# A conditioned transformer block on one core: q and k turned by one transposing DMA a sequence instead of by TensorE and DVE

## The edit

- A DMA that transposes on the way takes `stack[p]` (128 x 2048 bf16, 512 KB) to all of `qkT[u]`, one a sequence, issued by SyncE two steps ahead (`turn`). The sixteen transposes (`front_T`) and the two copies (`evacuate_T`) are gone, with the waits on them; the stack is free for the next sequence but one when its DMA has landed.
- The transposed maxima move from the banks of x and of q, k, v to the bank that the transposes used, so waits between these fall away.
- On TensorE the matmuls of the mask and of the scores by query now follow each other directly; the transposes of the maxima come before or after the pair, and other pieces are reordered on all engines. On SyncE the small DMAs of the maxima come first, then the gate's row, then `turn`.
- The loads of the MLP's weights are issued after the first step's DMAs instead of at the start.

```diff
-        B_XT, B_QKV, B_QKT, B_CTX = 0, 1, 2, 7
+        B_XT, B_QKV, B_M, B_CTX = 0, 1, 2, 7
         S_BANK = (3, 4)
         ST_BANK = (5, 6)
         H_BANK = (2, 3, 4, 2, 3)
 
-        m_slot = [bank[k][:, 448:512].bitcast(BF16) for k in (B_XT, B_QKV)]
+        m_slot = [bank[B_M][:, 64 * h:64 * h + 64].bitcast(BF16) for h in range(2)]
...
-            sp.dma_start(w1[:, :], W1[0:KA, :]).then_inc(s["w1_in"], 16)
...
+            def load_mlp():
+
+                sp.dma_start(w1[:, :], W1[0:KA, :]).then_inc(s["w1_in"], 16)
...
+            def turn(i, u):
+
+                b, p = 4 * i + u, u % 2
+                sp.wait_ge(s["stack_ready"], b + 1)
+                if due(4 * b - 12):
+                    sp.wait_ge(s["st_done"], 4 * b - 12)
+                sp.nop(nofuse=True)
+                sp.dma_start_transpose(out=qkT[u][:, :, :, :].rearrange("p w j t -> p (w j) t"), in_=stack[p][:, :])\
+                    .then_inc(s[f"turned{p}"], 16)
...
             def step(i, u, behind, more):
+                if behind >= 1 and more >= -1:
+                    place_maxima(*later(i, u, -1), 1)
                 if behind >= 2:
                     load_gate(*later(i, u, -2))
-                if behind >= 1 and more >= -1:
-                    place_maxima(*later(i, u, -1), 1)
                 if behind == 0:
                     sp.wait_ge(s["gates_ev"], 1)
                     sp.dma_start(gates_dram.rearrange("b (n d) -> b n d", n=2), gates[:, :, :]).then_inc(s["gates_out"], 16)
                 if more >= 0:
                     place_maxima(i, u, 0)
+                if more >= 2:
+                    turn(*later(i, u, 2))
+                if behind == 0:
+                    load_mlp()
                 if behind == 1:
                     sp.wait_ge(s["gates_out"], 16)
 
+            turn(0, 0)
+            turn(0, 1)
             sequences(sp, step)
...
             def step(i, u, behind, more):
                 if behind >= 3:
                     add_attention(*later(i, u, -3))
-                if behind >= 1 and more >= -1:
-                    select(*later(i, u, -1), 0, 0)
                 if more >= 0:
                     maxima_parts(i, u, 0)
                 if behind >= 1 and more >= -1:
+                    select(*later(i, u, -1), 0, 0)
                     select(*later(i, u, -1), 0, 1)
                 if more >= 2:
                     split(*later(i, u, 2))
+                if more >= 0:
+                    maxima_parts(i, u, 1)
                 if more >= 5:
                     repeat1(*later(i, u, 5))
                 if behind >= 1 and more >= -1:
                     select(*later(i, u, -1), 1, 0)
-                if more >= 0:
-                    maxima_parts(i, u, 1)
-                if behind >= 1 and more >= -1:
                     select(*later(i, u, -1), 1, 1)
...
                 b, p = 4 * i + u, u % 2
                 act.wait_ge(s["qkv_done"], b + 1)
                 if due(b - 1):
-                    act.wait_ge(s["kT_done"], b - 1)
+                    act.wait_ge(s[f"turned{p}"], 16 * (2 * i + u // 2))
                 for w in range(2):
                     src = bank[B_QKV][:, w * D:(w + 1) * D].rearrange("p (h d) -> p h d", h=H)
...
                 if more >= 3:
                     scale_y(*later(i, u, 3))
                 if behind >= 1 and more >= -1:
+                    exponentials(*later(i, u, -1), 0, 0)
                     evacuate_mT(*later(i, u, -1), 1)
-                    exponentials(*later(i, u, -1), 0, 0)
                     exponentials(*later(i, u, -1), 0, 1)
                 if more >= 2:
...
 
-            def evacuate_T(i, u, w):
-                b, p = 4 * i + u, u % 2
-                dve.wait_ge(s[("qT_done", "kT_done")[w]], b + 1)
-                if due(4 * b - 12):
-                    dve.wait_ge(s["st_done"], 4 * b - 12)
-                v.tensor_copy(qkT[u][:, w, :, :], bank[B_QKT][:, :].bitcast(BF16)
-                              .rearrange("p (j t) -> p j t", t=128)).then_inc(s[("qTev", "kTev")[w]], 1)
...
             residuals(0, 1)
-            evacuate_T(0, 0, 0)
             scale_y(0, 2)
             first_statistics(2, GROUPS[2], GROUPS[2] + 4)
-            evacuate_T(0, 0, 1)
             normalize(4, 0, "t_ready", "xT_done")
             first_statistics(2, GROUPS[2] + 4, GROUPS[3])
...
             def step(i, u, behind, more):
                 if behind >= 3:
                     gate_attention(*later(i, u, -3))
-                if behind >= 4:
-                    statistics(*later(i, u, -4))
                 if more == -2:
                     scale_y2(0, 0)
                 if more >= 0:
...
                     scale_y(*later(i, u, 3))
                 if more >= 2:
                     residuals(*later(i, u, 2))
-                if more >= 1:
-                    evacuate_T(*later(i, u, 1), 0)
                 if behind >= 2:
                     invert_sums(*later(i, u, -2))
                     divide(*later(i, u, -2))
...
                     w1_low_tail()
                 if behind == 0:
                     first_statistics(3, GROUPS[3], GROUPS[3] + 8)
+                if behind >= 4:
+                    statistics(*later(i, u, -4))
                 if more >= 0:
                     maxima(i, u, 1)
-                if more >= 1:
-                    evacuate_T(*later(i, u, 1), 1)
                 if behind == 0:
                     first_statistics(3, GROUPS[3] + 8, NB)
                     dve.wait_ge(s["stats"], 6)
...
                 pe.wait_ge(s["t_repeated"], b + 1)
                 if due(b):
                     pe.wait_ge(s["yT_ready"], b)
-                if due(2 * b - 7):
-                    pe.wait_ge(s["mT_ev"], 2 * b - 7)
                 transpose_y(bank[B_XT], tn[p]).then_inc(s["xT_done"], 1)
...
                     pe.wait_ge(s["resid_ready"], b)
-                if due(2 * b - 4):
-                    pe.wait_ge(s["mT_ev"], 2 * b - 4)
                 dst = bank[B_QKV][:, 0:3 * D]
...
 
-            def front_T(i, u, w):
-
-                b, p = 4 * i + u, u % 2
-                if w == 0:
-                    pe.wait_ge(s["stack_ready"], b + 1)
-                    if due(b):
-                        pe.wait_ge(s["kTev"], b)
-                else:
-                    pe.wait_ge(s["qTev"], b + 1)
-                dst = bank[B_QKT][:, :].bitcast(BF16)
-                for j in range(HH):
-                    src = stack[p][:, (w * H + 2 * j) * HS:(w * H + 2 * j + 2) * HS]
-                    last = tr(dst[:, j * 128:(j + 1) * 128], src, identb[:, :])
-                last.then_inc(s[("qT_done", "kT_done")[w]], 1)
-
             def operand(u, w, head, rows):
                 r = 64 * (head % 2)
                 return qkT[u][r:r + rows, w, head // 2, :]
 
                 b, p = 4 * i + u, u % 2
                 if h == 0:
-                    pe.wait_ge(s["kTev"], b + 1)
+                    pe.wait_ge(s[f"turned{p}"], 16 * (2 * i + u // 2 + 1))
                 for c in range(HH // 2):
                     for n, k in enumerate(S_BANK):
                         head = h * HH + 2 * c + n
 
                 b, p = 4 * i + u, u % 2
                 pe.wait_ge(s["mm_ready"], 2 * b + h + 1)
-                if h == 0:
-
-                    pe.wait_ge(s["yT_ready"], min(b + 4, NB) if isinstance(b, int) else b + 4)
-                else:
-
-                    pe.wait_ge(s["resid_ready"], min(b + 3, NB) if isinstance(b, int) else b + 3)
-                    if isinstance(b, int) and b == NB - 2:
-                        pe.wait_ge(s["scale_ev1"], 1)
-                    if isinstance(b, int) and b == NB - 1:
-                        pe.wait_ge(s["shift_placed1"], 1)
+                if due(2 * b + h):
+                    pe.wait_ge(s["mT_ev"], 2 * b + h)
                 tr(m_slot[h], mm[h][:, :], identb[:, :]).then_inc(s["mT_done"], 1)
 
             def scores_by_key(i, u, h):
             front_qkv(0, 1)
             front_x(0, 2)
             pe.wait_ge(s["vconsts"], 2)
-            front_T(0, 0, 0)
-            front_T(0, 0, 1)
             front_x(0, 3)
             pe.wait_ge(s["mask_ready"], 1)
             pe.wait_ge(s["wp_in"], 48)
                 one, two = later(i, u, -1), later(i, u, -2)
                 if more >= 0:
                     mask_scores(i, u, 0)
-                if behind >= 1 and more >= -1:
-                    transpose_m(*one, 1)
-                if more >= 0:
                     scores_by_query(i, u, 0)
                 if behind >= 1 and more >= -1:
                     scores_by_key(*one, 0)
+                    transpose_m(*one, 1)
                 if more >= 2:
                     front_qkv(*later(i, u, 2))
                 if more == 1:
                     second_modulation()
+                if more == 0:
+                    shift_weights(0)
+                if more == -1:
+                    shift_weights(1)
                 if behind >= 2:
```

(36 more changed lines are left out.)

## What the kernel has to compute

```python
mod = silu(c) @ Wa + ba
sh_msa, sc_msa, g_msa, sh_mlp, sc_mlp, g_mlp = jnp.split(mod, 6, axis=1)
x = x + g_msa[:, None, :] * _attn(_modulate(_ln(x), sh_msa, sc_msa), Wq, Wk, Wv, Wp, bp)
x = x + g_mlp[:, None, :] * _mlp(_modulate(_ln(x), sh_mlp, sc_mlp), W1, b1, W2, b2)

def _attn(x, Wq, Wk, Wv, Wp, bp):        # q, k, v: [b, 16, 128, 9]
    scores = jnp.einsum('bhqd,bhkd->bhqk', q, k) / np.sqrt(HD)
    scores = jnp.where(jnp.triu(jnp.ones((t, t), bool), k=1), -jnp.inf, scores)
    w = jax.nn.softmax(scores, axis=-1)
    ctx = jnp.einsum('bhqk,bhkd->bhqd', w, v).transpose(0, 2, 1, 3).reshape(b, t, d)
    return ctx @ Wp + bp

def _mlp(x, W1, b1, W2, b2):
    return silu(x @ W1 + b1) @ W2 + b2
```

## The kernel as it stood

| | |
|---|---|
| median of 3 runs | 363.91 us (363.47 to 364.35) |
| profiled execution, its own time | 362.06 us |
| profiled execution, span of the profile | 360.3 us |
| granted TensorE clock, mean | 0.972 |
| PE busy | 328.9 us (91%) |
| DVE busy | 246.4 us (68%) |
| ACT busy | 236.1 us (66%) |
| POOL busy | 210.5 us (58%) |

### Profiler output for the unedited kernel

How to read it: one execution, slowest core, us unless ns; L and a number is a source line. 1 busy time by engine, 2 the same in 40 slices (tenths; PEclk the granted TensorE clock), 3 DMA queues, 4 the chain that set the end, 5 groups by cost and what they waited for, 6 DMA issues and landing times.

```text
span 360.3 us, 13129 instructions
## 1 busy us (share of the span) xinstructions
PE 328.9 (91%) x4086; PEld 253.4 (70%) x4086; DVE 246.4 (68%) x665; ACT 236.1 (66%) x611; POOL 210.5 (58%) x524
## 2 busy tenths in 40 slices
PE   5748599999999999999999999988689799999996
PEld 3234367676777677777777776765459699999996
DVE  5459598788788788788788888867446435434531
ACT  4133577787777877877878877744357466776672
POOL 6333377787787778778778778775314523223222
PEclk9999599999999999999999999999869999999999
DMA  3910000001000000000000000100001232332232
GB/s 86 318 41 7 0 12 19 12 16 15 12 9 14 13 9 13 15 9 11 16 9 13 18 13 15 17 11 11 15 5 25 60 55 45 64 65 41 58 66 49
DMA packets 21681, 11.75 MB, mean 33 GB/s; under 512 B 3488, under 2 KB 21331, under 8 KB 21652
## 3 DMA queue, kind: packets, MB, share of 16 engines
q1 hardware_dynamic: 21652, 11.39, 14.8%
HBM read 8.73 MB, written 2.40 MB: 31 GB/s over the span
## 4 chain that ended last, share of the span: by engine, by line
PE 76%; DVE 9%; ACT 5%; POOL 4%; issue 3%; SPq 1%; DMA 1%; ACTq 0%; POOLq 0%; DVEq 0%
PE bank L1352 10%; PE bank L1199 9%; PE bank L1120 7%; PE bank L1148 5%; PE bank L1136 5%; PE bank L1220 4%; PE bank L1179 4%; PE bank L1099 3%; PE bank L1208 3%; PE bank L1337 3%; PE bank L1340 2%; PE bank L1339 2%; PE bank L1338 2%; PE bank L1077 2%; PE bank L1221 2%
## 5 line engine op out<-in xcount | busy, mean ns | idle before, releaser
L422 POOL TENSOR_SCALAR_AFFINE_SELECT P<-P 128x512 f32<-128x512 f32 x128 | 81.2, 635 | 33.0 <-ACT P L609 32.9
L826 DVE TENSOR_REDUCE mx<-bank 128x4 f32<-128x512 f32 x128 | 82.1, 683 | 6.0 <-PE bank L1148 4.5
L609 ACT ACTIVATE P<-bank 128x512 f32<-128x512 f32 x128 | 72.6, 594 | 16.0 <-PE bank L1179 15.9
L699 ACT ACTIVATE hT<-bank,b1c 128x256 f32<-128x256 f32 (+1 forms) x80 | 36.6, 473 | 30.0 <-PE bank L1340 29.9
L835 DVE COPY qkT<-bank 128x1024 bf16<-128x1024 bf16 x64 | 43.6, 681 | 4.0 <-PE bank L1120 4.0
L1120 PE MATMUL bank<-identb,stack 128*128 128x128 bf16 x512 | 40.9, 225 | 1.9 <-POOL stack L413 1.1
L1352 PE MATMUL bank<-w,hT 128*128 128x144 f32 (+1 forms) x320 | 42.0, 286 | 0.0
L600 ACT COPY mT<-bank 16x128 bf16<-16x128 bf16 x64 | 16.2, 254 | 38.8 <-PE bank L1167 38.8
L386 POOL COPY tn<-tn 128x32 f32<-128x32 f32 x64 | 13.4, 212 | 47.8 <-DVE tn L789 47.0
L1352 PEld LDWEIGHTS bank<-w,hT 128*128 128x128 f32 (+1 forms) x320 | 40.2, 190 | 0.0
L1120 PEld LDWEIGHTS bank<-identb,stack 128*128 128x128 bf16 x512 | 32.6, 100 | 9.8 <-issue 8.3
(11 more groups left out here) (161 smaller groups left out, 763.2 us busy)
## 6 DMA issues: line engine op xcount, KB each, us to landing
bcg<-gates SPq DMA_DIRECT2D x64, 72.0 KB, 2.9
out<-xr SPq DMA_DIRECT2D x15, 144.0 KB, 2.7
qkT<-mT SPq DMA_DIRECT2D x128, 2.0 KB
xr<-in_x SPq DMA_DIRECT2D x1, 1152.0 KB, 7.3
xr<-in_x SPq DMA_DIRECT2D x1, 576.0 KB, 5.0
w<-in_L_cond_W SPq DMA_DIRECT2D x2, 288.0 KB
xr<-in_x SPq DMA_DIRECT2D x1, 432.0 KB, 3.6
wa_a<-in_L_cond_Wa SPq DMA_DIRECT2D x1, 288.0 KB
```

The lines of the kernel that those rows point to most:

```text
L422: g.affine_select(out=part, in_=part, compare_op=ALU.is_ge, fill=0.0, base=0, pattern=[[0, HH // 2], [1, 128]], channel_multiplier=-1).the ...
L609: a.activation(P[p][h][:, n * HH // 2:(n + 1) * HH // 2, :], bank[ST_BANK[n]][:, :].rearrange("p (h t) -> p h t", t=128), ACT.Exp, scale=S ...
L699: a.activation(hT[q][0:n, c, :], bank[H_BANK[c]][0:n, 0:256], ACT.Silu, bias=b1c[0:n, c:c + 1]).then_inc(s["silu_done"], 1)
L826: v.tensor_reduce(mx[:, h, n * HH // 2:(n + 1) * HH // 2], bank[k][:, :].rearrange("p (h t) -> p h t", t=128), AX.X, ALU.max)\
```

## Measured

Run time went up by 5.8%.

The changed kernel takes 385.61 us (median; 382.45 to 389.07) against 363.69 us before: slower, by a ratio of 1.0578 (95% interval 1.0497 to 1.0659). The profiled execution has a span of 380.7 us, 20.4 us more than before.

A forecast was written before the change was run, and what follows sets the result against it. The prediction took TensorE's chain of waits to bound the attention: 364 us before, less 20 us from about 30 shorter steps, plus 3 us at the start, gives 347 us, range 338 to 390.

The forecast's parts named there:

- TensorE sets the pace, and 1.00 us a sequence leaves its chain: Attention: TensorE carries the chain of waits, 6.86 us; losing sixteen transposes (1.00 us a sequence) leaves it needing 5.86 us.
- I take 6.2 us a step: Attention step, with some waits on other engines showing on TensorE: 6.2 us, over about 30 steps a gain of 20 us.
- the 0.66 us forecast: Attention: predicted saving per step, from 6.86 us to 6.2 us, for about 30 steps in full flow.
- the DMA path (398 us): Attention: late maxima or turned operands let the DMA path set an 8 us step, about 398 us; slower overall had chance 0.36.
- The first two sequences wait for a DMA; I charge 3 us: Start: the first two sequences wait for a 512 KB DMA instead of for TensorE; an estimated loss of 3 us.
- The transposing DMA holds SyncE or the queue: Attention: the DMA delays maxima or turned operands; at 8 us a step about 398 us; slower overall had chance 0.36.

## Looking back

### Why the prediction was wrong

**The main cause of the loss.** The kernel became slower, 385.61 us (384.52 without its slowest run, from which the differences below are taken) in place of 363.69 us, because the new order of work closes a chain of waits, not because of the transposing DMA. TensorE turns the context back, then computes the second half of the scores by key; ScalarE must run an exponential on those scores before it copies the turned context; TensorE's projection waits for that copy. With the copy put ahead of that exponential on ScalarE, and nothing else changed, the kernel took 352.75 us and the step fell from 7.13 to 6.32 us. With the scores put ahead of the turning on TensorE instead, as they stood before the change, it took 353.61 us.

**"TensorE sets the pace, and 1.00 us a sequence leaves its chain": right in size, not enough.** TensorE did lose the work. But with the transposes gone in the order of before, the step was still 6.86 us, the same as with them, and the kernel took 371.17 us: a loop over ScalarE, TensorE and GpSimd was about as long. I read this so that the loop lay hidden under TensorE's full queue, and the transposes filled waits that the other engines made anyway; no run shows it directly.

**"I take 6.2 us a step": the step that failed.** It was worked out from busy times (5.6, 5.3 and 5.2 us of the other engines in 6.86), with 0.34 us added to TensorE's own 5.86 us for waits. These waits came to 7.13 - 5.86 = 1.27 us in a regular step. Busy times say nothing of the order in which engines with fixed orders hand work to each other. The changed kernel ran at 7.13 us a step with no engine full: TensorE, the busiest, had 16.46 us of work in 20 us. The diff showed one half of the fault, the scores moved behind the turning on TensorE. The other half, an exponential ahead of the copy on ScalarE, stood in the kernel before already, where TensorE's weight loads waited 0.3 us at most for the copy (100 to 240 us). The prediction did not follow these two lists against each other. With the one swap a step took 6.32 us, 6.38 on average over 26 steps in place of 6.81 before: 0.43 us of the 0.66 us forecast were free to be gained.

**The range holds the time by luck.** 385.61 us lies within 338 to 390 us, but the only way to a time so far above the forecast that the prediction priced was the DMA path (398 us), and that was not the cause.

**The clock was left out.** In four of 26 steps of the changed kernel TensorE's granted clock fell to the lower of its levels, 1.2 GHz in place of 2.4, for about 3 us, and each of these steps took 1.5 us more. With 13 useless transposes a sequence put into TensorE's two longest waits, the mean clock from 80 to 250 us went from 0.96 to 1.00 and the kernel took 376.61 us, 7.9 us less. The Trainium skill, "TensorE: Matmul & The Clock Gate", section "What's actually happening", says that the clock is throttled by default and that activity releases it. The run with the 13 transposes agrees: TensorE was busy for 160.99 in place of 142.33 of 170 us, and the falls were gone. What tips the clock here stays open: with the DMA in the old order TensorE was busy for 127.07 of 150 us without a fall, in the changed kernel for 126.08 us with them.

**"The first two sequences wait for a DMA; I charge 3 us": 4.6 us, mostly from another part of the change.** TensorE waited 2.66 us for the first transposing DMA, but the first scores came only 1.1 us later than before (28.97 in place of 27.85 us). GpSimd waits 7.5 us for the MLP's weights, whose loads were moved behind the first step's DMAs. With these loads put back the first copy of a context came 3.4 us earlier, and the kernel took 379.79 us, 4.7 us less.

**"The transposing DMA holds SyncE or the queue": the way to a slower kernel that was named, and not the one that came.** The DMA landed in 4.3 us, within a step. With 28 of the 32 DMAs left out the kernel took 385.34 us, the same as with them, at the same step of 7.13 us.

What is not settled: which single wait limits the step of 6.32 us after the swap; that was not tried.

### What to carry to other kernels

When work leaves the busiest engine, its share of busy time is not yet the gain: write down, for one step, in which order each engine takes its pieces, and follow the longest loop through them, since it may be as long as the queue that hid it. When a change also reorders engines, look for a piece that now waits behind another whose input was moved later; a single such pair cost this kernel about 32 of 385 us, some 6 us of it by the lower clock. A load moved later is charged to the first engine that works in order and waits for it.

### What the runs showed of the hardware

A transposing DMA of 128 x 2048 bf16 (512 KB) landed 4.3 us after its issue, the plain load of 576 KB after 5.1 us, so here one was about as fast as the other; the first ran from SBUF to SBUF, the second from HBM. The Trainium skill, "Advanced Engine Details and Errata", section "X-Bar Transpose (TRN2)", says that such DMAs are as fast as regular ones; these two rows agree. Its issue held SyncE for longer than the small copies, about 1.9 us against 0.62 us:

```profile
L277 SPq DMA_DIRECT2D qkT<-mT x88: 616/624/672, 100.3 to 259.7; - x88
L287 SPq DMA_TRANSPOSE qkT<-stack x22: 1503/1897/2090, 102.3 to 256.6; - x22
```

These are the DMA issues on the tile qkT in the changed kernel, 100 to 260 us: shortest, median and longest in ns. The clock fell in four of 26 steps with no single wait of TensorE in a step over 0.7 us in the timeline, and more work on TensorE made the kernel faster (376.61 in place of 384.52 us).
